# Order of TensorE's work around the turned heads and the expert outputs of a perceiver layer

**Trace summary.** One profiled execution on the slowest core, in us unless ns is written; L12 is line 12 of the kernel. 1 busy time (PEld: TensorE's weight loads), 2 busy tenths in 40 slices (PEclk: granted clock), 3 DMA queues, 4 the chain that ended last, 5 costly groups with the idle time before them and its releaser, 6 DMA issues.

```text
span 208.5 us, 3896 instructions; the slowest of 8 cores (207.1 to 208.5 us)
## 1 busy us (share of the span) xinstructions
PE 196.6 (94%) x1296; PEld 148.8 (71%) x1301; DVE 167.6 (80%) x460; ACT 147.5 (71%) x280; POOL 72.5 (35%) x95
## 2 busy tenths in 40 slices
PE   7899998999999999999999999999999898897993
PEld 2367857888788888888888878888876655675542
DVE  2689998768899888899888899989965556786572
ACT  3557738976789879999879789879736275446540
POOL 3244894499830166620166565000001111000300
PEclk9999999999999999999999999999999999999999
DMA  3999994200000000000067000000031000000000
GB/s 58 286 266 97 232 334 172 82 2 0 0 3 0 2 0 3 0 2 0 0 185 243 2 2 0 3 2 0 0 95 21 0 5 0 3 0 3 0 0 6
DMA packets 7234, 10.99 MB, mean 53 GB/s; under 512 B 784, under 2 KB 4656, under 8 KB 7088
## 3 DMA queue, kind: packets, MB, share of 16 engines
q1 hardware_dynamic: 6928, 10.64, 19.1%
q10 hardware_dynamic: 288, 0.11, 0.2%
HBM read 10.72 MB, written 0.03 MB: 52 GB/s over the span
## 4 chain that ended last, share of the span: by engine, by line
PE 79%; DVE 10%; DMA 3%; issue 3%; ACT 2%; POOL 1%; SPq 0%; POOLq 0%; DVEq 0%; ACTq 0%
PE ps_s L547 28%; PE ps_o L547 23%; PE mx L547 21%; PE setup L547 4%; DMA xf<-in_ctx 3%; DVE stats L1422 1%; DVE junk L1489 1%; POOL rstd L1821 1%; DVE mv L1428 1%; ACT L1229 1%; DVE Ql L1482 1%; DVE xf L1436 1%; POOL lrs L1915 1%; ACT arena L1325 0%; DVE lst L1584 0%
## 5 line engine op out<-in xcount | busy, mean ns | idle before, releaser
L1204 ACT ACTIVATE prob<-ps_s,maskb 128x512 f32<-128x512 f32 x68 | 46.9, 690 | 6.4 <-PE ps_s L547 5.3
L1210 ACT CAST probh<-prob 128x512 fp32r<-128x512 f32 x68 | 42.2, 620 | 10.1 <-PE ps_o L547 8.2
L1489 DVE CUSTOM_DVE_ANT_0 junk<-mx,maskrow 128x512 bf16<-128x512 f32 x64 | 41.5, 688 | 4.5 <-PE mx L547 4.4
L470 POOL TENSOR_TENSOR probl<-prob,probh 128x512 fp32r<-128x512 f32 x25 | 32.4, 1299 | 21.3 <-ACT probh L1210 21.3
L470 DVE TENSOR_TENSOR probl<-prob,probh 128x512 fp32r<-128x512 f32 x42 | 31.4, 752 | 2.2 <-ACT probh L1210 1.9
L547 PE MATMUL ps_s<-Ql,xTh 128*128 128x512 f32 x68 | 27.3, 402 | 0.0
L547 PE MATMUL mx<-xTh,Qh 128*128 128x512 f32 (+1 forms) x80 | 26.5, 391 | 0.6 <-DVE mxs L1489 0.2
L547 PE MATMUL ps_s<-Qh,xTl 128*128 128x512 f32 x68 | 26.8, 395 | 0.0
L547 PE MATMUL ps_s<-Qh,xTh 128*128 128x512 f32 x68 | 26.8, 394 | 0.0
L547 PE MATMUL ps_o<-probl,xh 128*128 128x512 f32 x63 | 25.5, 405 | 0.0
L547 PE MATMUL ps_o<-probh,xl 128*128 128x512 f32 x63 | 24.7, 393 | 0.0
(11 more groups left out here) (384 smaller groups left out, 363.4 us busy)
## 6 DMA issues: line engine op xcount, KB each, us to landing
w2q<-in_w SPq DMA_DIRECT2D x1, 1152.0 KB, 15.0
xf<-in_ctx SPq DMA_DIRECT2D x2, 512.0 KB, 7.9
xf<-in_ctxT SPq DMA_DIRECT2D x1, 1024.0 KB, 6.0
wkT<-in_ctx SPq DMA_DIRECT2D x1, 1024.0 KB, 8.0
wsq<-in_squares SPq DMA_DIRECT2D x1, 652.0 KB, 9.4
prob<-in_swiglu_out SPq DMA_DIRECT2D x1, 576.0 KB, 5.3
arena<-in_Wkv SPq DMA_DIRECT2D x1, 512.0 KB, 9.9
arena<-in_Wout SPq DMA_DIRECT2D x1, 512.0 KB, 11.3
```

The costliest lines, as they stand in the source:

```text
L470: eng.tensor_tensor(probl[:, n % 3, :], prob[:, n % 3, :], probh[:, n % 3, :].bitcast(F32), ALU.subtract).then_inc(s_pl[low_engine(n)], 1)
L1204: act.activation(prob[:, n % 3, :], ps_s[n % 2][:, :], ACT.Exp, bias=maskb[:, i:i + 1]).then_inc(s_exp, 1)
L1210: act.copy(probh[:, n % 3, :], prob[:, n % 3, :]).then_inc(s_ph, 1)
L1489: mx_done(dve.tensor_tensor_reduce(junk[:, MX_NUMBER[step] % MXB, :], mx[:, :], maskrow[:, 512 * c:512 * c + 512], 1.0, -3.0e38, ALU.add, ...
```

**Old kernel.**

| | before |
|---|---|
| time, median of 3 runs | 210.6 us (210.53 to 210.77) |
| profiled execution, own time | 210.25 us |
| its span, slowest core (6) | 208.5 us |
| spans of the eight cores | 207.1 to 208.5 us |
| TensorE busy | 196.6 us (94%) |
| VectorE busy | 167.6 us (80%) |
| ScalarE busy | 147.5 us (71%) |
| GpSimd busy | 72.5 us (35%) |
| granted TensorE clock, mean of each core | 0.997 to 1.000 |

**Computes.**

```
x = x + L0_xattn(ctx, layernorm(x), mask)        # 16 heads of 64, 2048 keys
x = x + L0_attn(layernorm(x))                    # softplus squared, causal, projection + bias
x = x + L0_ffn(layernorm(x))                     # top 2 of 8 experts (SwiGLU) and a shared one
x = x + L1_xattn(layernorm(x), ctx)
x = x + L1_attn(layernorm(x))
x = x + L1_ffn(layernorm(x))

L0_attn:  out = sum_k attn * v;  return out @ w_proj.T + b_proj
L0_ffn:   h = layernorm(x);  y = sum_e gate_e * ((silu(h @ w1[e]) * (h @ w3[e])) @ w2[e]) + shared
```

**Change tried.** The three products that need only the old row (`own` and its row sums) are issued ahead of the turned heads instead of behind them. The fillers between the sums and the turned heads (two of 512 columns) go, and one of 256 columns stands behind the turned heads. The filler ahead of the expert turns has 256 columns instead of 512. The first two experts' output products stand ahead of the turn of block 3 instead of ahead of block 4.

```diff
             full(last)
-            keep_warm(2)
+            pe.wait_ge(c_stacked, 1)
+            pe.wait_ge(a_bias, 1)
+            row, turned_row = start("a_proj"), start("f_hT")
+            mm(row[:, 0:P], twice[0:R, :], own, True, False)
+            mm(turned_row[:, 0:R], own, ident[0:R, 0:R], True, False)
+            mm(turned_row[:, 0:R], row_sums[0:R, :].to_broadcast([R, P]), mean_stacked[0:R, :], False, False)
             pe.wait_ge(a_out, 1)
             tl = start("a_oT")
             for par in range(2):
                 r = slice(R * par, R * par + R)
                 last = mm(tl[r, 0:R], o128[r, 0:R], ident[r, r])
             full(last)
-            pe.wait_ge(c_stacked, 1)
-            pe.wait_ge(a_bias, 1)
-            row, turned_row = start("a_proj"), start("f_hT")
-            mm(row[:, 0:P], twice[0:R, :], own, True, False)
-            mm(turned_row[:, 0:R], own, ident[0:R, 0:R], True, False)
-            mm(turned_row[:, 0:R], row_sums[0:R, :].to_broadcast([R, P]), mean_stacked[0:R, :], False, False)
+            keep_warm(1, 256)
             pe.wait_ge(a_means, 1)
             pe.wait_ge(read["a_oT"], 1)
             full(mm(row[:, 0:P], t128, wT[:, 3, :], False, True))
@@
             turn(2, 3)
-            keep_warm(1)
+            keep_warm(1, 256)
@@
             for n in range(FU):
-                if n == FU - 1:
+                if n == FU - 2:
                     experts_out = start("f_y")
                     expert_outputs(0)
                 tl = start(f"f_t{n}")
```

**Outcome.** About level: a run takes 0.4% more time than it did.

| | before | after |
|---|---|---|
| time, median of 19 runs each, measured together | 210.62 us (209.99 to 211.49) | 211.52 us (210.53 to 212.48) |
| ratio after / before | | 1.004, 95% interval 1.0024 to 1.0056 |
| profiled execution, own time | 210.25 us | 210.73 us |
| its span, slowest core | 208.5 us | 208.9 us (core 1) |
| mean granted TensorE clock of the cores | 0.997 to 1.000 | 0.984 to 0.992 |

What follows compares the result with a forecast made beforehand. The prediction took TensorE's work at the heads to lie in the unbroken chain of waits. Gains of 0.2 us there plus 0.15 us in the expert stage made 0.35 us, giving 210.25 us, range 209.9 to 210.7.

Steps and rivals of the forecast that it cites:

- granted clock, 1.00 in these stretches, could drop: Matmul-bound tail: with two 512-column fillers replaced and another halved, the clock could drop, costing an estimated 1 us: 211.6 us.
- the way to the other side: The strongest way to a slower kernel, a clock drop giving 211.6 us; slower by over 0.2% had chance 0.11.
- hold it back by about 0.35 us: At the heads' turn: copy ready by 163.90, projection only at 164.30, delayed about 0.35 us by the old-row products.
- 0.1 to 0.15 us late: At the heads' turn: old-row products moved ahead end near 163.35, so the heads are turned 0.1 to 0.15 us late.
- about 0.2 us won: At the projection: copy ready near 164.05, start near 164.1 instead of 164.30, about 0.2 us won.
- fill part of TensorE's wait: Expert stage: the first experts' four products, moved ahead of block 3, fill part of that wait: 0.1 to 0.2 us won.
- so the 0.2 us is kept: After the projection: statistics, router, table load and experts depend on TensorE's work in turn, so its 0.2 us gain lasts.
- The 0.80 us: Expert stage, block 3's turn (170.46) to last fourteen products (171.26): holds two turns and four products, the four about 0.31 us.

**Why the forecast of a gain was wrong.**

The main cause of the loss is TensorE's clock. The change took 768 columns of fillers (products of a zero tile whose result nobody reads) out between the sums with the values and the projection, and the granted clock then fell from 1.00 (2.4 GHz) to 0.50 (1.2 GHz) for 3.41 or 6.83 us in 85% of the executions of a core, against 18% before. The time went from 210.62 to 211.52 us. With the old order and only the fillers cut (two of 512 columns to one of 256) the kernel took 211.78 us beside 210.57 before and the clock fell in 94%; with only the attention part of the change 211.49 us and 90%; with only the expert part 210.57 us and 21%.

- **"The granted clock, 1.00 in these stretches, could drop": 211.6 us.** This was named as the way to the other side and priced within 0.1 us, but it was given a chance of 0.11 and had no term in the sum. This is the step that failed: the fillers were treated as free to take away because the clock read 1.00 with them. That reading says nothing of the margin, and the margin was thin: even with them the clock fell in 18% of a core's executions, of which the one profile showed none in this stretch. By the Trainium skill, TensorE: Matmul & The Clock Gate, section "What's actually happening", a monitor sets the clock by how busy the engine has recently been, between 1.2 and 2.4 GHz; the traces agree, with 0.50 and 1.00 as the two levels. The same page, section "HAM oscillation — how this bites in real kernels", ties the fall to idle gaps of the engine. Here the traces differ: with the fillers cut in the old order, one core's clock fell at 165.57 us, and TensorE shows as busy for 1.65 of the 2.00 us from 162 and for 1.39 of the next 2.00, with a filler's record missing; its longest idle time there is 0.61 us. What it did before the fall was narrow work: 32 products of 9 columns in 1.41 us, then products of 64 and 128 columns.
- **The old-row products "hold it back by about 0.35 us", it being the projection.** Nearly right: the projection started 0.40 us behind the copy's end before (1.64 less 1.24, both counted from the end of the sums with the values), 0.11 us after (1.52 less 1.41).
- **The heads turned "0.1 to 0.15 us late", and "about 0.2 us won" at the projection.** The direction was right, the size half. The heads came 0.17 us late, and the 0.11 us from copy to projection had been put at 0.05. So 0.29 less 0.17 leaves 0.12 us at the projection, and 0.11 us further on, on the core whose clock held with the attention part alone (there the expert outputs are added to the row 9.68 us behind the sums' end instead of 9.79).
- **The four products "fill part of TensorE's wait" for block 3, 0.1 to 0.2 us won.** Wrong: 0.00 us. The 0.80 us between the starts of two groups of instructions was taken to hold waiting of TensorE, but it is what the work takes: 0.22 us for the turn of block 3, 0.37 for the four products and 0.21 for the turn of block 4 (with this part of the change alone 0.37, 0.26 and 0.20). The wait for block 3 was at most 0.03 us. The same work in another order ended at the same time, 9.79 us behind the sums' end in both.
- **Statistics, router, table load and experts follow in turn, "so the 0.2 us is kept".** It holds at full clock. At half clock the four products of 512 columns take 1.96 us instead of 1.06, and TensorE ends the chain from the router on; that turned 0.11 us of gain into a loss of 0.45 to 1.0 us on cores with the short fall and 2.0 us with the long one, in the profiled execution, at the point where VectorE adds the expert outputs to the row (before 9.79 us behind the sums' end, after 10.24 to 10.78, and 11.78).

Two fillers of 512 columns behind the turned heads, in the new order, brought the falls to 46% and the time to 210.75 us, not measurably different from before (210.57 us). That the cut of fillers brings the loss is shown by the old order, in which the cut alone gave it whole. What stays open is how the falls of this kernel beyond those of before divide between the order of the narrow products and the later place of the fillers: no kernel had the new order with fillers right behind the sums. Three of the four falls in the profiled execution of that kernel had begun before its fillers did, which points to the place.

**What to carry to other kernels.**

Before taking a filler away, count how often the clock falls with it, over cores and executions, rather than read one profile at 1.00; and do not take a busy TensorE for a safe clock: here it was busy with narrow products nearly throughout and the clock fell all the same. Replacing a filler with useful but narrow products is not a trade of equals: here 0.11 us was won and 0.9 us paid. More fillers are no insurance either: three instead of one behind the projection took the falls of the changed kernel from 85% to 62%, but its time from 211.52 to 212.2 us; in the kernel with two whole fillers behind the turned heads they left the falls at 49% (46% without them). Once the clock had fallen they stood in front of the work.

**What the runs showed of the hardware.**

- The clock fell with hardly an idle moment of TensorE: on core 4 of the changed kernel it fell at 162.42 us of the span, and the engine was busy for all of the 2.00 us from 160 to 162 and idle for 0.16 us behind that. What it ran there was narrow. In the kernel before, core 4 shows the same 2.00 us busy there, and its clock held.
- All 38 falls of the eight profiled executions ahead of the last 1.3 us lasted 3.41 or 6.83 us, to within 0.01 us, and they began at other points of the same program on each core: 1.45 to 3.15 us behind the sums' end in one execution of the changed kernel.
- Three fillers of 512 columns were harmless at full clock: VectorE's addition of the expert outputs to the row came 9.68 us behind the end of the sums with the values, with and without two of them. With the clock at half over most of them they took 1.47 us, and that addition came after 11.07 us; falls of the same length in the changed kernel, which has one filler there, began later and gave 10.24 to 10.78 us.
